# Per-position 16x16 matrices kept compact in DRAM and spread to block diagonal form on chip

## The edit

The tables in DRAM hold each 16x16 matrix once, in rows of 1 KB for each partition and chunk. SyncE loads a chunk by a single transfer into a staging buffer (three for each ring). ScalarE spreads the add chunks: eight ACTIVATEs of 128x256 for a chunk, one for each diagonal block, with the block mask as scale, two after every copy unit. VectorE spreads the copy chunks unit by unit: one multiply of 128x512 by the mask after every add unit, into a ring of eight units. Every weight matrix is now contiguous in SBUF, where before its columns were two elements apart. The zeroing of the rings, the half mask and the second copies are gone. In the prologue, TensorE alternates the table products of the odd layers with the first copy units, and scratch moves from the tile buffer to ring and result slots. The issue of x and results stays on ScalarE's queue; a load of x now also waits for copy_mm itself.

```diff
-ADD_RING, COPY_RING = 3, 2
+ADD_RING = 3
+COPY_UNITS = 8
+AHEAD = 2
+STAGED = 3
 X_SLOTS, OUT_SLOTS = 4, 3
-QUADS = 4
-QP = P // QUADS
-COMPACT = C * G16
-RUN = 2 * COMPACT
+COMPACT = G16 * C
+UNIT = PER * P
 TABLE = P * G16
-A_BLOCK = QP * RUN
-B_BLOCK = P * RUN
-GI = 2
-GO = G16 // GI
-SEGMENT = 2 * C * GI
+LAYER = K * COMPACT
+PARTS = 4
 DMA = 16
...
-        copy_ring = [sb(f"copy_ring{r}", TABLE) for r in range(COPY_RING)]
+        copy_ring = [sb(f"copy_ring{r}", UNIT) for r in range(COPY_UNITS)]
+        add_stage = [sb(f"add_stage{r}", COMPACT) for r in range(STAGED)]
+        copy_stage = [sb(f"copy_stage{r}", COMPACT) for r in range(STAGED)]
...
-            def load_tables(slot, landed, by_time, at, layer, k):
-                source = table_a if by_time else table_b
-                start = ((at * L + layer) * K + k) * (A_BLOCK if by_time else B_BLOCK)
-                for quad in range(QUADS):
-                    src = bass.AP(tensor=source.tensor, offset=start + (0 if by_time else quad * QP * RUN),
-                                  ap=[[RUN, QP], [SEGMENT, GO], [1, SEGMENT]])
-                    dst = slot[quad * QP:(quad + 1) * QP, :].rearrange("p (o f) -> p o f", o=GO)
-                    nc.sync.dma_start(dst[:, :, quad * SEGMENT:(quad + 1) * SEGMENT], src).then_inc(landed, DMA)
...
+            def table_rows(by_time, at, layer, k):
+                start = (at * L + layer) * LAYER * (C if by_time else P) + k * COMPACT
+                return bass.AP(tensor=(table_a if by_time else table_b).tensor, offset=start,
+                               ap=([[0, G8], [LAYER, C]] if by_time else [[LAYER, P]]) + [[1, COMPACT]])
+
...
+            def stage_add(q):
+                tile, ph, k = q // (PHASES * K), q // K % PHASES, q % K
...
+                        sp.wait_ge(hard_saved[j], HARD // 2 * DMA)
+                if q >= STAGED:
+                    sp.wait_ge(add_ready, q - STAGED + 1)
+                nc.sync.dma_start(add_stage[q % STAGED][:, :], table_rows(ph % 2 == 0, chunk if ph % 2 == 0 else st, ph, k)
+                                  ).then_inc(add_staged[q % STAGED], DMA)
...
+            def stage_copy(c):
+                i = c - K
+                tile, ph, k = i // (PHASES * K), i // K % PHASES, i % K
...
-                if q >= COPY_RING:
-                    sp.wait_ge(copy_mm, (q - COPY_RING + 1) * PER)
-                load_tables(copy_ring[q % COPY_RING], copy_table_in[q % COPY_RING], by_time, chunk if by_time else st,
-                            (ph + 1) % L, k)
+                if c >= STAGED:
+                    sp.wait_ge(copy_ready, (c - STAGED + 1) * G16 // PER)
+                nc.sync.dma_start(copy_stage[c % STAGED][:, :],
+                                  table_rows(ph % 2 == 0, chunk if ph % 2 == 0 else st, (ph + 1) % L, k)
+                                  ).then_inc(copy_staged[c % STAGED], DMA)
...
             for tile in range(TILES):
                 for ph in range(PHASES):
                     for k in range(K):
-                        load_add(tile, ph, k)
-                        if tile + 1 < TILES or ph + 1 < PHASES:
-                            load_copy(tile, ph, k)
+                        i = add_chunk(tile, ph, k)
+                        if K + i + STAGED < TILES * PHASES * K:
+                            stage_copy(K + i + STAGED)
+                        if i + 5 < TILES * PHASES * K:
+                            stage_add(i + 5)
...
                 bank, slot, j = add_psum[n % BANKS], add_ring[q % ADD_RING], a if ph % 2 == 0 else 1 - a
                 if u * PER % G16 == 0:
-                    pe.wait_ge(add_table_in[q % ADD_RING], (q // ADD_RING + 1) * QUADS * DMA)
+                    pe.wait_ge(add_ready, q + 1)
...
-                    last = nc.tensor.matmul(bank[:, i * P:(i + 1) * P], stationary(slot, (u * PER + i) % G16), x,
+                    last = nc.tensor.matmul(bank[:, i * P:(i + 1) * P], matrix(slot, (u * PER + i) % G16), x,
                                             start=True, stop=True)
                 last.then_inc(add_mm, 1)
...
-                bank, slot, j = copy_psum[n % BANKS], copy_ring[q % COPY_RING], 1 - a if ph % 2 == 0 else a
-                if u * PER % G16 == 0:
-                    pe.wait_ge(copy_table_in[q % COPY_RING], (q // COPY_RING + 1) * QUADS * DMA)
+                bank, slot, j = copy_psum[n % BANKS], copy_ring[n % COPY_UNITS], 1 - a if ph % 2 == 0 else a
+                pe.wait_ge(copy_ready, n + 1)
...
+                    last = nc.tensor.matmul(bank[:, i * P:(i + 1) * P], matrix(slot, i), x, start=True, stop=True)
                 last.then_inc(copy_mm, 1)
...
             for j in range(HARD):
                 hard_unit(j)
-            for u in range(first_part, UNITS):
-                copy_unit(-1, PHASES - 1, u)
+                copy_unit(-1, PHASES - 1, j)
             pe.wait_ge(hard_built, HARD)
...
+            def next_x(tile, h):
+                g = x_part(tile, h)
+                if g + X_SLOTS < TILES * H:
+                    act.wait_ge(copy_mm, copy_index(tile, PHASES - 1, (h + 1) * SH // PER))
+                    act.wait_ge(paired, g + 1)
+                    load_x(g + X_SLOTS)
...
+            def expand_add(q, part):
+                if part == 0:
+                    act.wait_ge(add_staged[q % STAGED], (q // STAGED + 1) * DMA)
+                    if q >= ADD_RING:
+                        act.wait_ge(add_mm, (q - ADD_RING + 1) * G16 // PER)
+                    elif q == 1:
+                        act.wait_ge(hard_ready, 3 * HARD)
+                wide = blocks_of(add_ring[q % ADD_RING][:, :])
+                for b in range(part * G8 // PARTS, (part + 1) * G8 // PARTS):
+                    last = nc.scalar.activation(wide[:, :, b], matrices(add_stage[q % STAGED][:, :]), ACT.Copy,
+                                                scale=block[:, b:b + 1])
+                if part == PARTS - 1:
+                    last.then_inc(add_ready, 1)
...
+            for u in range(UNITS):
+                copy_unit(-1, PHASES - 1, u)
+                if u % 2 == 1:
+                    next_x(-1, u // 2)
+            for q in range(ADD_RING):
+                for part in range(PARTS):
+                    expand_add(q, part)
+
+            def expand_step(m):
+                expand_add(ADD_RING + m // PARTS, m % PARTS)
+
+            for tile in range(TILES):
+                for ph in range(PHASES):
+                    if tile + 1 == TILES and ph + 1 == PHASES:
+                        break
+                    for u in range(UNITS):
+                        if ph == PHASES - 1 and u % 2 == 0:
+                            store_out(tile, u // 2)
+                        copy_unit(tile, ph, u)
+                        m = add_index(tile, ph, u) - 1
+                        if m >= 0:
+                            expand_step(m)
+                        if ph == PHASES - 1 and u % 2 == 1:
+                            next_x(tile, u // 2)
...
+            def expand_copy(n):
+
+                c = n * PER // G16
+                if n * PER % G16 == 0:
+                    dve.wait_ge(copy_staged[c % STAGED], (c // STAGED + 1) * DMA)
+                if n >= COPY_UNITS:
+                    dve.wait_ge(copy_mm, n - COPY_UNITS + 1)
+                part = matrices(copy_stage[c % STAGED][:, :])[:, n * PER % G16:n * PER % G16 + PER]
+                nc.vector.tensor_tensor(blocks_of(copy_ring[n % COPY_UNITS][:, :]),
+                                        part.unsqueeze(2).to_broadcast([P, PER, G8, C]),
+                                        block.unsqueeze(1).unsqueeze(3).to_broadcast([P, PER, G8, C]), ALU.mult
+                                        ).then_inc(copy_ready, 1)
...
                 build_hard(j)
+                expand_copy(j)
+            for n in range(UNITS, UNITS + AHEAD):
+                expand_copy(n)
             for tile in range(TILES):
                 for ph in range(PHASES):
                     for u in range(UNITS):
                         add_unit(tile, ph, u)
+                        n = copy_index(tile, ph, u) + AHEAD
+                        if n < TILES * PER_TILE:
+                            expand_copy(n)
...
+                if a_parts or b_parts:
                     pool.wait_ge(pool_a_saved, a_parts * DMA)
-                for h in range(2):
-                    nc.gpsimd.tensor_tensor(halves_of(grid_a[:, h * RUN:(h + 1) * RUN])[:, h],
-                                            flat(total.rearrange("p g n -> p n g")),
-                                            flat(other.rearrange("p g n -> p n g")), ALU.add).then_inc(pool_step, 1)
-                pool.wait_ge(pool_step, steps + 3)
-                steps += 3
-                start = (chunk * L + layer) * K * A_BLOCK
-                rows = table_a[start:start + K * A_BLOCK].rearrange("(k h m f) -> k h m f", k=K, h=2, m=C)
-                for h in range(2):
```

(177 more changed lines are left out.)

72 lines of the change are left out of this document (15 added, 57 removed).

## What the kernel has to compute

```python
wi = w + jnp.eye(m)
ret = jnp.einsum('BGMTS,GMN->BGNTS', x, wi)
hq = jnp.einsum('BGMTS,BTGIM->BGITS', x, qw1)
ret = ret + jnp.einsum('BGITS,BTGIM->BGMTS', hq, qw2)
hk = jnp.einsum('BGMTS,BSGIM->BGITS', x, kw1)
ret = ret + jnp.einsum('BGITS,BSGIM->BGMTS', hk, kw2)
ret = ret + jnp.einsum('BGMTS,BTGM->BGMTS', x, qdd)
ret = ret + jnp.einsum('BGMTS,BSGM->BGMTS', x, kdd)
```

## Baseline

| | before |
|---|---|
| time, median of 3 runs | 8538.97 us (8537.52 to 8542.69) |
| profiled execution: time / span | 8538.08 / 8536.3 us |
| granted TensorE clock, mean | 0.973 of full speed |
| TensorE busy (PE) | 7991.8 us, 94% |
| VectorE (DVE) / ScalarE (ACT) / GpSimd (POOL) busy | 2964.0 / 2455.7 / 1190.3 us |
| moved by DMA | 1163.77 MB in 2,884,045 packets, of them 2,271,000 under 512 B |
| chain that ended last | PE 77%, DMA 12%, the sync queue 9% |

### Its profile

The page is one execution under the profiler, slowest core; times in us unless marked ns, Lnnn a source line. Parts: engine busy times, 40 slices in busy tenths (PEclk is TensorE's granted clock), DMA queues, the critical chain, the costliest instruction groups (busy, mean ns, idle before and its releaser), DMA issues.

```text
span 8536.3 us, 157223 instructions
## 1 busy us (share of the span) xinstructions
PE 7991.8 (94%) x65728; PEld 7940.4 (93%) x65728; DVE 2964.0 (35%) x4394; ACT 2455.7 (29%) x4102; POOL 1190.3 (14%) x1318
## 2 busy tenths in 40 slices
PE   4999999999999999999999999999999999999999
PEld 3999999999999999999999999999999999999999
DVE  6333333333333333333333333333333333333334
ACT  1322232222232222322223322223222223322222
POOL 2222212222111221112000000000000000000000
PEclk7999999999999999999999999999999999999999
DMA  4466654566545665456555455554455554455554
GB/s 146 113 155 161 155 145 117 140 162 160 149 115 123 156 156 145 114 127 159 142 146 130 98 132 144 142 143 115 100 142 146 144 144 111 105 143 141 145 136 105
DMA packets 2884045, 1163.77 MB, mean 136 GB/s; under 512 B 2271000, under 2 KB 2795800, under 8 KB 2883352
## 3 DMA queue, kind: packets, MB, share of 16 engines
q1 hardware_dynamic: 2242840, 555.94, 29.6%
q10 hardware_dynamic: 606208, 536.94, 21.5%
q0 software_dynamic: 34304, 60.85, 2.7%
HBM read 834.20 MB, written 318.77 MB: 135 GB/s over the span
## 4 chain that ended last, share of the span: by engine, by line
PE 77%; DMA 12%; SPq 9%; DVE 1%; issue 1%; DVEq 0%
PE add_psum L348 39%; PE copy_psum L373 38%; SPq L257 8%; DMA add_ring<-table_b 7%; DMA add_ring<-table_a 4%; DMA buf<-k_coef 1%; DMA copy_ring<-table_a 0%; DMA copy_ring<-table_b 0%; DVE buf L502 0%; DVE buf L518 0%; DVE buf L513 0%; DVE buf L522 0%; DVE buf L483 0%; DVE buf L476 0%; DVE buf L498 0%
## 5 line engine op out<-in xcount | busy, mean ns | idle before, releaser
L348 PE MATMUL add_psum<-buf,add_ring 128*128 128x128 f32 x32768 | 4554.7, 283 | 346.5 <-DMA add_ring<-table_b 232.4
L348 PEld LDWEIGHTS add_psum<-buf,add_ring 128*128 128x128 f32 x32768 | 4229.4, 200 | 373.8 <-DMA add_ring<-table_b 250.7
L420 ACT ACTIVATE buf<-copy_psum 128x512 f32<-128x512 f32 x4096 | 2445.3, 597 | 6039.8 <-PE copy_psum L373 6032.1
L534 DVE TENSOR_TENSOR buf<-add_psum,buf 128x512 f32<-128x512 f32 x3072 | 2123.3, 691 | 3950.9 <-PE add_psum L348 3950.9
L373 PE MATMUL copy_psum<-buf,copy_ring 128*128 128x128 f32 x24576 | 3379.6, 281 | 54.6 <-DMA copy_ring<-table_a 54.4
L373 PEld LDWEIGHTS copy_psum<-buf,copy_ring 128*128 128x128 f32 x24576 | 3146.6, 198 | 61.4 <-DMA copy_ring<-table_a 61.3
L643 POOL COPY buf<-x_plain 128x1024 f32<-128x1024 f32 x512 | 578.9, 1131 | 6607.3 <-PE add_psum L348 6489.8
L373 PE MATMUL copy_psum<-x_plain,copy_ring 128*128 128x128 f32 x8192 | 1157.9, 289 | 118.9 <-DMA copy_ring<-table_b 118.1
L539 DVE TENSOR_TENSOR result<-add_psum,buf 128x512 f32<-128x512 f32 x1024 | 705.6, 691 | 1549.0 <-PE add_psum L348 1407.4
L373 PEld LDWEIGHTS copy_psum<-x_plain,copy_ring 128*128 128x128 f32 x8192 | 1083.4, 204 | 124.3 <-DMA copy_ring<-table_b 123.9
L571 POOL TENSOR_TENSOR second<-second,first 128x512 f32<-128x512 f32 x80 | 85.0, 1062 | 460.6 <-DMA first<-q_coef 378.8
(11 more groups left out here) (30 smaller groups left out, 230.2 us busy)
## 6 DMA issues: line engine op xcount, KB each, us to landing
x_plain<-x_s ACTq DMA_DIRECT2D x512, 512.0 KB, 5.0
out<-result ACTq DMA_DIRECT2D x512, 512.0 KB, 6.7
copy_ring<-table_b SPq DMA_DIRECT2D x2048, 64.0 KB, 2.4
add_ring<-table_a SPq DMA_DIRECT2D x2048, 64.0 KB, 2.3
copy_ring<-table_a SPq DMA_DIRECT2D x2048, 64.0 KB, 2.3
add_ring<-table_b SPq DMA_DIRECT2D x2048, 64.0 KB, 2.4
table_a<-grid_a POOLq DMA_DIRECT2D x128, 256.0 KB, 5.2
second<-q_second POOLq DMA_DIRECT2D x64, 256.0 KB, 5.4
```

Source lines behind the costliest of these rows:

```text
L348: last = nc.tensor.matmul(bank[:, i * P:(i + 1) * P], stationary(slot, (u * PER + i) % G16), x, start=True, stop=True)
L420: nc.scalar.activation(region(a if ph % 2 == 0 or ph == PHASES - 1 else 1 - a, ph % 2 == 0, u), bank_view(copy_psum[n % BANKS], ph % 2 == ...
L534: nc.vector.tensor_tensor(old, bank_view(bank, ph % 2 == 0), old, ALU.add).then_inc(added, 1)
```

## A guess before measuring

The prediction took TensorE to set the order after the prologue: about 220 us of prologue, 7694 us for about 65,310 matrix instructions at 0.118 us and some 30 us for the rest gave 7945 us, range 7860 to 8120 us.

## Measured

New time over old: 0.8884, so faster.

| | before | after |
|---|---|---|
| time, median | 8540.83 us (8537.52 to 8552.24, 4 runs) | 7589.26 us (7586.93 to 7591.25, 4 runs) |
| span of the profiled execution | 8536.3 us | 7589.5 us |
| TensorE busy / idle (span less busy) | 7991.8 / 544.5 us | 7432.0 / 157.5 us |
| granted TensorE clock, mean | 0.973 | 0.997 |

The ratio is 0.8884, with a 95% interval from 0.8868 to 0.8899: faster by 11%, and by more than the range of the prediction allowed. TensorE's idle time fell by 387 us and its busy time by 560 us, although it executes the same 65,728 matrix instructions.

What follows compares the result with a forecast made beforehand.

Steps and rivals of the forecast that it cites:

- staging chunks ahead would keep late loads off the path: Table loads: one transfer per chunk and up to three chunks staged ahead take 346.5 us of add-load waits off TensorE's path.
- the clock would come back once the waits were gone: TensorE's granted clock, at a mean of 0.98 in a 3000 us stretch, was expected back at nearly 1.00.
- the spreading fits beside TensorE: Per unit of 1.88 us, VectorE needs 1.34 us and ScalarE about 1.4 us, at most 1.79 us.
- The way to a slower time: ScalarE's fixed-order work exceeds 1.88 us per unit; at 2.1 us the run takes 8820 us; chance of slower 0.06.
- the pace of TensorE itself: TensorE after the prologue: sixteen matrix instructions per add unit of 1.88 us, so 0.118 us each.
- The sum: Whole run: about 220 us prologue, 7694 us of matrix instructions and some 30 us for the rest give 7945 us.
- what contiguous weights might give: Weights in the changed kernel: contiguous ones may also load quicker, which the prediction did not count.

## Afterwards

### Why the prediction was right about the waits and wrong about TensorE's pace

The main cause of the gain is that TensorE no longer waits for table loads (behind the first 230 us the kernel before waited 346.5 us for them before add units and 65.3 us before copy units, the kernel after not at all), and the second is that it reads contiguous weights. Of 951.6 us, 335 us are the weights: with the two-element spacing put back into the changed kernel, and nothing else of it undone, it took 7924.6 us against 7589.3 us. The other 617 us or so are what the rest of the change gives. Between the profiles of the kernel before and of that kernel with spaced weights, whose cadence without waits is equal, TensorE's idle time falls from 544.5 to 7919.4 - 7784.2 = 135.2 us, by 409 us, and its busy time from 7991.8 to 7784.2 us, by 208 us, while the mean granted clock rises from 0.973 to 0.998.

That staging chunks ahead would keep late loads off the path was right. In the kernel before, the sync queue put each add load behind a copy load that waited for its own slot. When only this order was changed, with the old bytes and the old weights, the time fell from 8530.93 to 8040.1 us, the waits for add chunks from 346.5 to 1.8 us, and TensorE's idle time from 544.5 to 200.5 us. The 115.5 us between that time and the 7924.6 us of the changed kernel with spaced weights were not taken apart; the waits for copy loads that were left, 66.1 us behind the first 230 us, are among them. The other way round, table loads as heavy as the old ones in the changed kernel (2,893,250 packets, 1164.82 MB) brought no wait for a table back; together with a copy ring of six units in place of eight they cost 123 us, which show as waits for result slots and slower landing of x and results. The prediction took the fewer transfers for a chunk (one in place of four) and the staging together as one reason; the runs put most of it on asking earlier.

That the clock would come back once the waits were gone was right. In the kernel before, a pair of waits of 2.0 and 2.9 us was followed by 6 us at a mean granted clock of 0.58, in which TensorE got through 34 instructions where it otherwise gets through 53. After the change the granted clock is 1.00 in every stretch looked at behind the first 220 us.

That the spreading fits beside TensorE was right: for an add and a copy unit together ScalarE is busy for 1.38 us (1.4 us were expected, 1.79 us was the bound) and VectorE for 1.32 us (1.34 us expected). That both come so close is in part luck: ScalarE's copy and two spreads have lengths of 0.597 and 2 x 0.499 us, 1.60 us in all, and VectorE's add and spread 0.69 and 0.74 us, 1.43 us in all; the busy time is less because instructions of one engine overlap at their ends, which the prediction did not name. The way to a slower time, ScalarE at 2.1 us for a pair of units, did not come about; ScalarE still waits 1843 us in all for TensorE's copy units.

The step that failed is the pace of TensorE itself. The sum took 0.118 us for a matrix instruction, read from stretches of the kernel before without waits, and put what contiguous weights might give at nothing, without a reason. Measured, an instruction takes 1.79 / 16 = 0.112 us, or 1.81 / 16 = 0.113 us in some phases. The 65,310 instructions behind the prologue then come to about 7350 us, not 7694 us. (7694 us is 65,310 times 1.885 / 16 = 0.1178 us; the rounded 0.118 us gives 7707 us.) With the old pace the sum holds: it gave 7945 us, and the changed kernel with spaced weights, which has that pace, took 7924.6 us. The change in the weights' layout stood in the diff, and the low end of the range, 7860 us, left no room for what it gave.

The Trainium skill, page "SBUF — State Buffer", section "Door 1: The DMA port swizzle (why `[64,N]` ≈ `[32,N]`)", says that accesses to one 16-byte line run at full speed, so that float32 data can be read with a step of up to four elements for free. By that rule the layout would have been worth nothing. These runs differ: a step of two elements in the weights costs 335 us here, and the measurement decides.

### What to carry to other kernels

When TensorE is the bound, compare its cadence in stretches without waits before and after a change of layout: idle time and cadence are separate terms, and the step at which weights lie in SBUF belongs to the second. Where waits for loads remain, look first at what stands before the load in its queue; here, exchanging two requests was worth 491 us of 8531, where halving the table bytes and making their pieces longer was worth some 123 us in the changed kernel (one run, which had a smaller copy ring too). Count a wait of TensorE with the slow microseconds behind it, since in this kernel 409 us less of idle time brought 208 us more from the clock.

### What the runs showed of the hardware beyond that

With weights two elements apart, units take 1.10 or 1.11 us in all four phases looked at, whatever the order in which x is read. With contiguous weights two speeds appear: mostly 1.05 us where x is read contiguous or in pairs, and 1.07 us where it is read at a step of two elements (all units of the second phase, and the add units of the last). The last phase of the kernel after holds both side by side, the add units at a step of two and the copy units contiguous:

```profile
3190.53 1.07 PE L348 MATMUL add_psum<-buf,add_ring 128*128 128x128 f32 x8
3191.45 1.05 PE L371 MATMUL copy_psum<-x_plain,copy_ring 128*128 128x128 f32 x8
```

So the step at which x, the moving operand, is read seems to cost something too, less than that of the weights, and at most 0.01 us of it shows beside spaced weights. No run changed this step alone.

VectorE's spread takes 0.68 us alone and 1.24 us beside GpSimd operations in these lines, and up to 1.62 us in other stretches. Timeline of the kernel after:

```profile
3006.46 0.69 DVE L546 TENSOR_TENSOR buf<-add_psum,buf 128x512 f32<-128x512 f32 x1
3007.02 0.74 POOL L614 TENSOR_TENSOR second<-second,w_eye 128x256 f32<-128x256 f32 x1
...
3007.06 1.24 DVE L532 TENSOR_TENSOR copy_ring<-copy_stage,consts 128x512 f32<-128x512 f32 x1
...
3007.84 1.07 POOL L621 TENSOR_TENSOR grid<-second 128x256 f32<-128x256 f32 x1
...
3008.24 0.69 DVE L546 TENSOR_TENSOR buf<-add_psum,buf 128x512 f32<-128x512 f32 x1
...
3010.03 0.69 DVE L546 TENSOR_TENSOR buf<-add_psum,buf 128x512 f32<-128x512 f32 x1 [0.50 <-PE add_psum L348]
...
3010.64 0.68 DVE L532 TENSOR_TENSOR copy_ring<-copy_stage,consts 128x512 f32<-128x512 f32 x1
```

The first spread runs while GpSimd works (two operations, from 3007.02 and from 3007.84 us), the last one while GpSimd only issues transfers; VectorE's add of a PSUM bank at 3006.46 us, also beside a GpSimd operation, keeps its 0.69 us. The Trainium skill, page "SBUF — State Buffer", section "Who interferes with whom", says that a VectorE instruction with both inputs in SBUF contends with a GpSimd instruction that reads SBUF; the two spreads agree, 1.24 against 0.68 us. It costs TensorE no time in these lines: between the adds at 3006.46 and 3008.24 us VectorE has no idle time left, but that is 1.78 us and TensorE's 1.79 us hold; without a GpSimd operation VectorE then idles for 0.50 us.
